# Three edits to a graph-network kernel: order of VectorE work in the attention steps, GpSimd's two additions in the output product, and batched statistics in the digit-adding stage

## What was changed

First, in VectorE's attention step the accumulator's addition `add` comes right behind the scores, then `weigh`, then `lane_top`. Second, in the output product the division goes to ScalarE as eight multiplications of 64 columns, the bias becomes one more product (two rows of ones against the bias in two parts), and the second residual goes from GpSimd to VectorE. Third, in the digit stage the statistics of all 25 tiles come first, then one root and one reciprocal for all, and then the normalizations, even tiles on VectorE and odd tiles on ScalarE.

```diff
                 if live(i, u):
                     reduce(i, u)
-                    if u % MAC == MAC - 1:
-                        lane_top(i, u - MAC + 1)
-                if live(i, u - 4):
-                    weigh(i, u - 4)
                 if live(i, u - 5):
                     if isinstance(i, int) and i + u == 5:
                         dve.wait_ge(cleared, 3)
                     add(i, u - 5)
+                if live(i, u - 4):
+                    weigh(i, u - 4)
+                if live(i, u) and u % MAC == MAC - 1:
+                    lane_top(i, u - MAC + 1)
...
-            def add_bias(i, s):
-                pool.wait_ge(x_in[s], lap(i, s))
-                pool.sem_inc(pool_carrier, 1)
-                nc.gpsimd.tensor_tensor(xt[0:T, s, :], xt[0:T, s, :], b[0:T, :], ALU.add).then_inc(xb_ready, 1)
-
-            def second_residual(i, s):
-                pool.wait_ge(chain3, 3 * i + 2)
-                pool.sem_inc(pool_carrier, 1)
-                nc.gpsimd.tensor_tensor(x2[0:T, bass.ds(i * D, D)], x1[0:T, s, :], y[0:T, s, :],
-                                        ALU.add).then_inc(x2_ready, 1)
-
-            over(pool, NT, (0, add_bias), (1, second_residual))
...
-            over(act, NT, (0, high), (2, root))
+            def divide(i, s):
+                act.wait_ge(attT_psum, i + 1)
+                for h in range(H):
+                    t = nc.scalar.mul(att[0:T, s, h * DH:(h + 1) * DH], acc[0:T, bass.ds(i * AW + (EH + h * DH), DH)],
+                                      rden[0:T, bass.ds(i, 1), h:h + 1].rearrange("p o h -> p (o h)"))
+                t.then_inc(att_ready, 1)
+
+            act.wait_ge(rden_ready, 1)
+            over(act, NT, (0, divide), (1, high), (3, root))
...
+                nc.tensor.matmul(psM[0:T, s, :], ones[:, 0:T], b_st[:], start=True, stop=False)
                 for k in range(KT):
                     c = slice(k * T, (k + 1) * T)
                     t = product3(nc, psM[0:T, s, :], (attT_hi[:, s, c], attT_lo[:, s, c]),
-                                 (w_hi[:, k, :], w_lo[:, k, :]), k == 0, k == KT - 1)
+                                 (w_hi[:, k, :], w_lo[:, k, :]), False, k == KT - 1)
...
-            def divide(i, s):
-                dve.wait_ge(attT_psum, i + 1)
-                nc.vector.tensor_tensor(
-                    att[0:T, s, :].rearrange("p (h d) -> p h d", h=H),
-                    acc[0:T, bass.ds(i * AW + EH, D)].rearrange("p (h d) -> p h d", h=H),
-                    rden[0:T, bass.ds(i, 1), :].rearrange("p o h -> p h o").to_broadcast([T, H, DH]),
-                    ALU.mult).then_inc(att_ready, 1)
-
...
                                       y[0:T, s, 105:107].rearrange("p (f j) -> p f j", f=1))
+                nc.vector.tensor_tensor(x2[0:T, bass.ds(i * D, D)], x1[0:T, s, :], y[0:T, s, :],
+                                        ALU.add).then_inc(x2_ready, 1)
                 c3.end()
 
-            over(dve, NT, (0, divide), (1, low), (2, residual), (3, features))
+            over(dve, NT, (1, low), (2, residual), (3, features))
...
-            over(dve, NT, (0, statistics), (1, normalize))
+            for i in range(NT):
+                t = v.bn_stats(stats[0:T, i, :], x2[0:T, i * D:(i + 1) * D])
+            c.link(t)
+            for i in range(NT):
+                t = v.bn_aggr(mv[0:T, i, :], stats[0:T, i, :])
+            t.then_inc(var_ready, 1)
+            dve.wait_ge(std_ready, 1)
+            c.link(v.reciprocal(rstd[0:T], std[0:T]))
+            c.link(v.tensor_tensor(rstd[0:T], rstd[0:T], dis[0:T, :], ALU.mult))
+            v.scalar_tensor_tensor(out=nmean[0:T], in0=mv[0:T, :, 0], scalar=-1.0, in1=rstd[0:T], op0=ALU.mult,
+                                   op1=ALU.mult).then_inc(scale_ready, 1)
+            for i in range(0, NT, 2):
+                v.tensor_scalar(acc[0:T, i * AW:i * AW + D], x2[0:T, i * D:(i + 1) * D], mv[0:T, i, 0:1],
+                                rstd[0:T, i:i + 1], ALU.subtract, ALU.mult).then_inc(g_even, 1)
```

More of the change, by code:

```diff
@@ L1231, in attention_out @@
         w_lo = sb("w_ff_lo", [P, KT, D], F32R)
-        b = sb("b_ff", [P, D])
+        b = sb("b_ff", [2, D])
+        b_lo = sb("b_ff_lo", [2, D])
+        b_st = sb("b_ff_st", [2, D], F32R)
+        ones = sb("ones4", [2, P], F32R)
+        pair_i = sb("pair_i", [2, 1], I32)
+        pair = sb("pair", [2, 2])
         w16 = sb("w16", [P, 4 * 16])
@@ L1253, in attention_out @@
         x_in = [sem("p4_x_in0"), sem("p4_x_in1")]
[L1254 to L1257, removed]
+        att_ready, attT_psum, hi_ready, lo_ready, m_ready, x1_ready, var_ready, std_ready, x2_ready = (
+            sem("p4_" + n) for n in ("att_ready", "attT_psum", "hi_ready", "lo_ready", "m_ready", "x1_ready", "var_ready",
+                                     "std_ready", "x2_ready"))
+        bias_in, pair_ready, bias_hi, bias_ready, rden_ready = (
+            sem("p4_" + n) for n in ("bias_in", "pair_ready", "bias_hi", "bias_ready", "rden_ready"))
         tiles = acc[0:T, :].rearrange("p (t w) -> p t w", t=NT)
@@ L1263, in _ @@
             sp.dma_start(w[:], Wff.rearrange("(k p) n -> p k n", p=P)).then_inc(w_in, 16)
-            sp.dma_start(b[:], bff.rearrange("(o n) -> o n", o=1).to_broadcast([P, D])).then_inc(w_in, 16)
+            sp.dma_start(b[:], bff.rearrange("(o n) -> o n", o=1).to_broadcast([2, D])).then_inc(bias_in, 16)
             def load(i, s):
@@ L1275, in _ @@
             nc.gpsimd.iota(w16_i[:], [[0, 4], [-1, 16]], base=16, channel_multiplier=0).then_inc(w16_ready, 1)
-            pool.sem_inc(x2_ready, 2)
-            pool.wait_ge(w_in, 32)
-            def add_bias(i, s):
-                pool.wait_ge(x_in[s], lap(i, s))
-                pool.sem_inc(pool_carrier, 1)
-                nc.gpsimd.tensor_tensor(xt[0:T, s, :], xt[0:T, s, :], b[0:T, :], ALU.add).then_inc(xb_ready, 1)
-            def second_residual(i, s):
-                pool.wait_ge(chain3, 3 * i + 2)
-                pool.sem_inc(pool_carrier, 1)
-                nc.gpsimd.tensor_tensor(x2[0:T, bass.ds(i * D, D)], x1[0:T, s, :], y[0:T, s, :],
-                                        ALU.add).then_inc(x2_ready, 1)
-            over(pool, NT, (0, add_bias), (1, second_residual))
+            nc.gpsimd.iota(pair_i[:], [[0, 1]], base=0, channel_multiplier=1).then_inc(pair_ready, 1)
         @block.scalar
         def _(act):
-            act.wait_ge(w_in, 32)
+            act.wait_ge(bias_in, 16)
+            nc.scalar.copy(b_st[:], b[:]).then_inc(bias_hi, 1)
+            act.wait_ge(w_in, 16)
             nc.scalar.copy(w_hi[:], w[:]).then_inc(whi_ready, 1)
@@ L1330, in product @@
                     t = product3(nc, psM[0:T, s, :], (attT_hi[:, s, c], attT_lo[:, s, c]),
-                                 (w_hi[:, k, :], w_lo[:, k, :]), k == 0, k == KT - 1)
+                                 (w_hi[:, k, :], w_lo[:, k, :]), False, k == KT - 1)
                 t.then_inc(m_ready, 1)
+            pe.wait_ge(bias_ready, 1)
             over(pe, NT, (0, transposes), (1, product))
@@ L1338, in _ @@
             dve.sem_inc(x1_ready, 2)
+            dve.sem_inc(x2_ready, 2)
             dve.sem_inc(lo_ready, 2)
@@ L1349, in _ @@
             c.link(nc.vector.tensor_tensor(rden[0:T], rden[0:T], common, ALU.mult))
+            dve.sem_inc(rden_ready, 1)
+            nc.vector.memset(ones[:].bitcast(F32), 1.0)
+            dve.wait_ge(pair_ready, 1)
+            c.link(nc.vector.tensor_copy(pair[:, 0:1], pair_i[:]))
+            dve.wait_ge(bias_hi, 1)
+            c.link(nc.vector.tensor_tensor(b_lo[:], b[:], b_st[:].bitcast(F32), ALU.subtract))
+            c.link(nc.vector.tensor_scalar(pair[:, 1:2], pair[:, 0:1], -1.0, 1.0, ALU.mult, ALU.add))
+            c.link(nc.vector.tensor_scalar(b_lo[:], b_lo[:], pair[:, 0:1], None, ALU.mult))
+            nc.vector.scalar_tensor_tensor(out=b_st[:], in0=b_st[:].bitcast(F32), scalar=pair[:, 1:2], in1=b_lo[:],
+                                           op0=ALU.mult, op1=ALU.add).then_inc(bias_ready, 1)
             dve.wait_ge(w16_ready, 1)
@@ L1372, in residual @@
                 c1.start(i)
-                dve.wait_ge(xb_ready, i + 1)
+                dve.wait_ge(x_in[s], lap(i, s))
                 dve.wait_ge(m_ready, i + 3)
@@ L1724, in alu_out @@
         carry = sb("carry", [P, NT])
[L1725 to L1730, removed]
+        stats = sb("stats6", [P, NT, 6])
+        mv = sb("mv6", [P, NT, 2])
+        std = sb("std6", [P, NT])
+        rstd = sb("rstd6", [P, NT])
+        nmean = sb("nmean6", [P, NT])
+        i_ready, chain, var_ready, std_ready, scale_ready, g_even, g_odd, g_out, x2_ready = (
+            sem("p6_" + n) for n in ("iota_ready", "chain", "var_ready", "std_ready", "scale_ready", "g_even", "g_odd",
                                      "g_out", "x2_ready"))
@@ L1739, in _ @@
         def _(sp):
-            def store(i, s):
-                sp.wait_ge(g_ready, i + 1)
```

(11 more changed lines are left out.)

## What the kernel has to compute

```python
x = x + gnn_attention(layernorm(x), edge_index, Wk, bk, Wq, bq, Wv, bv, Wff, bff)   # stages of edit 1 and 2
x = x + digit_ffn(layernorm(x), Wa, ba, Ws, bs)                                     # edit 2 (features), edit 3 (result)
x = x + gcn_3_layers(layernorm(x), ...)                                             # its input g is written in edit 3
x = x + ternary_swiglu(layernorm(x), ...)

def gnn_attention(x, edge_index, ...):           # x [3125, 512], 53125 edges, 8 heads of 64
    K, Q, V = x @ Wk + bk, x @ Wq + bq, x @ Wv + bv
    att = exp(einsum('mhd,mhd->mh', Q[receivers], K[senders]) / 8 + 3 - max)
    agg = segment_sum(att / segment_sum(att)[receivers] * V[senders], receivers)
    return agg @ Wff + bff
```

## Where the time went without the edit

| what | before |
|---|---|
| time, median of 3 | 4246.93 us |
| the profiled execution: its own time, its span | 4244.9 us, 4243.1 us |
| granted TensorE clock, mean | 0.953 |
| attention, 900 to 1800 us: busy PE / DVE / ACT / POOL | 813.90 / 822.59 / 682.25 / 398.29 us |
| output product, 2100 to 2150 us: busy PE / DVE / ACT / POOL, clock | 33.59 / 46.92 / 6.97 / 19.97 us, 0.90 |
| digit stage, 2350 to 2400 us: busy PE / DVE / ACT, DMA share, rate | 0.00 / 21.98 / 4.02 us, 0.58, 214 GB/s |

### Profiler output for the unedited kernel

How to read it: one execution, slowest core, us unless ns; L and a number is a source line. 1 busy time by engine, 2 the same in 40 slices (tenths; PEclk the granted TensorE clock), 3 DMA queues, 4 the chain that set the end, 5 groups by cost and what they waited for, 6 DMA issues and landing times. The chain is left out here.

```text
span 4243.1 us, 62685 instructions
## 1 busy us (share of the span) xinstructions
PE 3499.0 (82%) x16587; PEld 2629.1 (62%) x16588; DVE 2527.2 (60%) x5146; ACT 1596.5 (38%) x4996; POOL 544.8 (13%) x542
## 2 busy tenths in 40 slices
PE   0279986777999999997666199989998996899999
PEld 0146653334555555554534178978887895798988
DVE  9877768888999999997975422422342312332321
ACT  0066644555877888776133211111110000321211
POOL 0000000004444444442310000000000000000000
PEclk9999998998999999998988599999999998999999
DMA  3031111237777777774100654675576543301010
GB/s 136 7 112 35 35 35 61 128 144 251 247 248 248 246 247 247 249 248 148 41 16 8 211 175 149 197 258 154 165 255 190 161 143 106 94 23 39 26 35 17
DMA packets 252920, 587.04 MB, mean 138 GB/s; under 512 B 24763, under 2 KB 120334, under 8 KB 251243
## 3 DMA queue, kind: packets, MB, share of 16 engines
q1 hardware_dynamic: 185963, 339.53, 24.7%
q0 software_dynamic: 66816, 245.68, 18.1%
HBM read 471.28 MB, written 113.69 MB: 138 GB/s over the span
## 5 line engine op out<-in xcount | busy, mean ns | idle before, releaser
L1985 PE MATMUL psA<-adj,x_hi 125*128 125x500 f32 (+1 forms) x2100 | 775.4, 369 | 135.0 <-DVE x_lo L2115 87.6
L1985 PE MATMUL psA<-adj,x_lo 125*128 125x500 f32 (+1 forms) x2100 | 772.3, 368 | 0.0
L987 POOL DMA_INDIRECT t_kv<-kv_d,t_index x464 | 469.5, 1012 | 851.3 <-PE t_psA L1100 434.3
L1100 PE MATMUL t_psA<-t_kv,t_oh 128*125 128x261 f32 x1856 | 462.4, 391 | 64.4 <-DVE acc L1179 50.6
L1985 PEld LDWEIGHTS psA<-adj,x_hi 125*128 125x128 f32 x2100 | 398.7, 190 | 186.4 <-DMA adj<-adj_d 137.1
L1100 PEld LDWEIGHTS t_psA<-t_kv,t_oh 128*125 128x125 f32 x1856 | 332.2, 187 | 241.0 <-issue 94.5
L1028 ACT ACTIVATE t_kv<-t_kv 128x64 f32<-128x64 f32 x1856 | 466.8, 334 | 6.2 <-issue 6.2
L1083 PE MATMUL t_psQ<-q,t_ohT 125*128 x928 | 446.4, 604 | 0.4 <-issue 0.3
L1985 PEld LDWEIGHTS psA<-adj,x_lo 125*128 125x128 f32 x2100 | 398.8, 190 | 46.3
L2079 DVE TENSOR_TENSOR z_lo<-psA,z_hi 128x500 fp32r<-128x500 f32 (+1 forms) x84 | 46.5, 616 | 602.7 <-ACT z_hi L2033 602.7
L2033 ACT CAST z_hi<-psA 128x500 fp32r<-128x500 f32 (+1 forms) x84 | 38.6, 547 | 795.4 <-PE psA L1985 795.4
(11 more groups left out here) (433 smaller groups left out, 6767.7 us busy)
## 6 DMA issues: line engine op xcount, KB each, us to landing
adj<-adj_d SPq DMA_DIRECT2D x300, 250.0 KB, 2.7
adj<-adj_d SPq DMA_DIRECT2D x225, 188.0 KB, 2.4
adj_d<-slab SPq DMA_DIRECT2D x4, 6250.0 KB, 17.2
adj_d<-slab SPq DMA_DIRECT2D x3, 4700.0 KB, 15.8
member<-key_d SPq DMA_DIRECT2D x8, 1664.0 KB, 19.8
hi_d<-st_hi SPq DMA_DIRECT2D x50, 256.0 KB
lo_d<-st_lo SPq DMA_DIRECT2D x50, 256.0 KB
x_hi<-hi_d SPq DMA_DIRECT2D x10, 1280.0 KB, 8.9
```

Of the source, the lines that this page charges most:

```text
L987: nc.gpsimd.indirect_dma_start(kv[:, 2 * (u % U) + h, :], None, kv_d, bass.IndirectOffsetOnAxis(ap=index[:, u // MAC % 2, col:col + 1], ax ...
L1100: t = nc.tensor.matmul(psA[0:T, a, 0:AH], oh[:, u % U, h, :], kv[:, 2 * (u % U) + h, D + a * AH:D + (a + 1) * AH], start=(h == 0), stop=(h ...
L1985: t = nc.tensor.matmul(psA[:, f, 0:w], xs[k][0:T, s, f * P:(f + 1) * P], ring[0:T, n % AR, 0:w], start=(s == 0 and k == 0), stop=(s == NT ...
```

## Forecast, written ahead of the run

The prediction took VectorE to bound the output product and the stores to end the digit stage. It summed 4246.9 - 36 (output product) + 9 (attention) - 2 (digit stage) = 4218 us, range 4192 to 4240.

## On the chip

The edit saved 1.3% of the run time.

The changed kernel takes 4191.56 us (median of 4 runs, 4190.19 to 4192.65) against 4246.72 us before (median of 4 runs in the same comparison): a ratio of 0.9873, with a 95% interval of 0.9861 to 0.9885. That is 55 us less, where 29 were forecast, and 0.4 us under the lower end of the range. The profiled execution has a span of 4188.3 us and a mean granted TensorE clock of 0.956.

What follows compares the result with a forecast made beforehand.

Steps and rivals of the forecast that it cites:

- The output product's sum: Output product: a tile falls from 6.2 to about 4.6 us on VectorE, about 36 us saved over 25 tiles.
- GpSimd's presence: Output product: with GpSimd silent, the marks on three columns fall from 1.02 to about 0.2 us, counted as 0.8 a tile.
- way to the other side: Delayed spreading costs 26 us in the attention; lowered TensorE clock leaves the output product saving only 10: about 4263 us.
- The attention's sign: Attention: a small loss, net +0.15 us x 58, about +9 us.
- the step that failed: Attention: spreading product ahead of the message sum delays the chain 0.3 to 0.45 us once in four steps; about 0.2 returns.
- The statement on the order: Attention: the message sum needs both the addition and the weighing of the step before, so their order alone moves nothing.
- The digit stage's time: Digit stage: queued stores (64.38 us) end it; finishing arithmetic sooner leaves the same bytes to move, -2 us.

## Afterwards

### Why the prediction was right in direction and half in size

**The main cause: GpSimd's two additions per tile held VectorE up in the output product.** VectorE worked there with hardly a pause (46.9 of 50 us), and one tile took it 6.20 us, and 4.36 after the change; the 24 steps from the first tile's residual addition to the last one's took 143.6 and 103.0 us, 41 of the 55 us gained. With the division put back on VectorE in the changed kernel, so that of this edit only the GpSimd additions were gone, the tile still fell to 4.95 us and the 24 steps to 115.6 us, though VectorE had taken one more addition over; the kernel took 4203.63 us. With two additions given to GpSimd in the changed kernel that no engine needs, the marks, a VectorE operation on three columns, went from 0.16 back to 1.03 us, ended when GpSimd's addition ended, and the kernel went from about 4192 to 4214.49 us. So it is not data that VectorE waited for there.

**The output product's sum was nearly right, its parts were not.** The prediction had 4.6 us a tile and 36 us saved; it was 4.36 us, and 41 us in the 24 steps or 44 in the stretch to the digit stage. Its own terms, 6.2 less 4.6, are 1.6 us a tile and 40 us for 25 tiles; it multiplied by 1.5 and rounded down to 36. It charged the division with 1.5 us of its own and GpSimd's presence with 0.8, in the marks alone. But the division's own length is 0.68 us; the other 1.1 us of its 1.76 were GpSimd's bias addition, at work in the same time. The trace before had this: the first divisions, in tiles where GpSimd was still idle, took 0.66 to 0.68 us, and that comparison was not made. The sum came out because the change removed both, and in that it was luck. In halves they do not add up: with the division alone moved to ScalarE and both additions left on GpSimd, the kernel took 4227.64 us, 18 us less than 4245.6, not the 38 that 1.5 us a tile would give, since the residual addition then waited 0.75 us a tile for the bias sum from GpSimd. The prediction's way to the other side, TensorE at a lowered clock holding the stage near its old pace, did not come: its granted clock was 1.00 between 2030 and 2080 us in the changed kernel, and 0.90 in 50 us of this stage before.

Which operations are held shows in the same traces. The marks (a tensor-scalar operation within SBUF) and the division (two operands in SBUF) were; the reduction of the nibbles (0.22 us) and the split of the transposed tile, with one operand in PSUM (0.67 us), kept their length beside a GpSimd addition. The Trainium skill, "SBUF — State Buffer", section "Who interferes with whom", says that GpSimd and VectorE share one pair of ports as an exclusive lock, that operations with two inputs in SBUF and tensor-scalar operations in a two-port mode take part in it, that reductions never do, and that whoever comes first keeps it for the whole instruction. The traces agree, in both directions: where VectorE's addition of 0.68 us had begun 0.17 us earlier, it was GpSimd's addition that took 1.64 instead of 1.28 us.

**The attention's sign was wrong.** The prediction said that the order of addition and weighing moves nothing by itself, that the maximum at the end of a step delays TensorE by 0.3 to 0.45 us once in four steps, and that about 0.2 us come back: 9 us lost. The stage became 11.8 us shorter. The delay came, but it did not reach the time: over the renewals of the maximum TensorE's message sum began 0.38 us after the end of VectorE's step, and 0.10 us before the change, so 0.28 us later; yet VectorE's wait for TensorE's product that expands Q fell, from 34.6 to 32.3 us in 200 steps. So the step that failed is the one from this delay to the kernel's time. The stage went at VectorE's pace (790.4 us with an operation in work, of the 843.5 that 200 steps take), and there the later maximum gained: with the lane maximum alone moved to the end, the kernel was 10 us faster, and 200 steps took 849.1 us instead of 856.0. The wait of 0.15 us behind the reduction is gone (7.7 us in 200 steps), but most of that comes back as idle time behind the maximum at every second renewal (5.8 us in that run, 7.1 after the whole change). More of the gain is that VectorE's operations overlap more, as the maximum's first one does with the one ahead of it, and that the maximum's last one is shorter (0.35 us on average before, 0.34 in that run, 0.29 after the whole change): time with an operation in work fell by 4.4 us in 200 steps, and by 7.4 after the whole change. The statement on the order failed as well: with the addition ahead of the weighing and the maximum left behind the reduction, the kernel was 35 us slower, since VectorE idled about 0.6 us ahead of the addition once in four steps (28.8 us in 200 steps). With the maximum last, the same swap gains: 843.5 us for 200 steps against 849.1. Why it gains those 5.6 us is not shown; that the idle time comes from reading the tile's number into a register is argued, not shown.

**The digit stage's time was nearly right, its reason only in part.** The prediction said that the stores end the stage, not the arithmetic, and gave 2 us. The arithmetic ended 23 us earlier, and the stage took 78.0 us against 77.6. What bound it was not only the bytes, as the prediction had it: the store of 125 partitions ahead of all others in the queue kept the DMA engines at a share of 0.33 and moved 128 GB/s for some 40 us. With that store in pieces of 112 and 13 partitions, the same bytes went at 345 GB/s, the stage took 52.2 us and the kernel 4167.63 us. So an earlier end of the arithmetic can be worth something here, but it stood behind one store: before the change the arithmetic ended 56.5 us into the stage, later than the 52.2 us in which the whole stage was now done. How much of those 26 us belongs to the third edit is not shown, as no run had the old arithmetic with the store in two pieces. The Trainium skill, "DMA: Bandwidth & Descriptors", section "Why a DMA increments its semaphore by 16 and not by 1", says that a transfer is spread over the largest number of engines up to 16 that divides the slowest dimension on both of its sides; for 125 that would be 5, for 112 it is 16. The shares of 0.33 and 1.02 agree with it, 5 of 16 being 0.31.

Of the 26 us between forecast and result, 21 are the attention's, and 8 the output product's, less about 3 in the digit stage and the rest.

### What to carry to other kernels

An operation whose length varies in one trace with what runs beside it (0.68 or 1.76 us for the same division) may be held by a neighbour: compare its shortest instance with its mean before charging the whole length to it. Work given to GpSimd to spare VectorE can cost VectorE more than doing it: here two additions moved off GpSimd shortened VectorE's step, even with one of them added to its own program. And when arithmetic ends sooner and the stage does not, look at the DMA share while it waits: here a flat third of the engines, with other stores queued behind it, came from the shape of one transfer and not from its bytes. And a delay that can be read off a trace costs only where something waits for it: here the message sum came 0.28 us later and VectorE, which set the pace, waited no longer.

### What was not expected of the hardware

- A GpSimd addition of 125x512 took 1.26 us with VectorE idle and 1.64 us when VectorE's addition of two SBUF operands had begun 0.17 us before it.
- A store of 6.4 MB from 125 partitions moved 128 GB/s; most of it from 112 partitions moved 345 GB/s, on the same queue.
- On VectorE the same two operations, swapped, gave 5.6 us in 200 steps in one surrounding order and cost 27 us (883.1 against 856.0) in another, by an idle time of about 0.6 us for which the profile names no cause.
